# A gated attention and sparse feed-forward layer: ReLU and block marks kept in PSUM, softmax normalisation on GpSimd, and new instruction orders on four engines

## The chip, the cores and the metric

The kernel runs on one core of a Trainium2 chip. The metric is device time in microseconds (us) of one execution; lower is better. TensorE (PE) multiplies matrices, VectorE (DVE) and ScalarE (ACT) do element-wise work, GpSimd (POOL) does element-wise work on SBUF only, SyncE (SP) issues DMAs. The engines run side by side, each works through its own instruction list in order, and semaphores tie the lists together.

## The reference

The input `x` is 16 x 64 x 512; two samples (2 x 64 = 128 rows) make one tile, so there are eight tiles of 128 x 512. Cut to what matters:

```
n   = layernorm(x)                      # over the last axis
q,k,v = Wq n, Wk ctx, Wv ctx            # 64 x 64 weights
att = softmax(q^T k / 8)                # 512 x 64 per sample
x   = x + tanh(g_xattn) * (Wskip n + v att^T)
f   = layernorm(x)
inter = f c1^T c2^T                     # rank 16, 1792 columns
idx = argmax of inter in each block of 32 columns   (first maximum)
h   = relu(f . w1[idx])                 # one of 32 survives per block
out = x + tanh(g_ffn) * (h w2[idx])
```

The kernel does not gather rows of `w1` and `w2`. It computes all 1792 products, sets those that are not their block's first maximum to zero, and multiplies by all of `w2`.

## The kernel before, in words

**Precision.** Every fp32 operand of a product is split into a high part in the format of TensorE (`fp32r`) and a low part (value minus high part), and a product is three matmuls: hi x hi, hi x lo, lo x hi (`three_passes`, L336 to L339). So each weight chunk and each intermediate has a "high" step (a copy, on ACT) and a "low" step (a subtraction, on DVE or POOL): `w1_high`/`w1_low`, `w2_high`/`w2_low`, `hT_high`/`hT_low` and so on.

**Stages for a tile t.** Layernorm 1 (`mean`, `mean1`, `centre`, `rstd1_step`, `norm1`, `up_high`, `up_low`), `AV` (the keys' and values' products) with `AV_high` and `AV_low`, `energy`, `row_max`, `exps`, `inv_sums`, `normalise`, `turn_probs` (transposes), `PT_high`, `PT_low`, `xattn`, `x2_step` (residual and statistics), `rstd2_step`, `xf_step`, `turn_xf`, `xfT_high`, `xfT_low`, `low_rank` (times c1), `t_high`, `t_low`.

**Feed-forward.** Tiles go in pairs p = 0 to 3. The 14 chunks of 128 hidden columns form seven steps s for `HT(p,s)` (two chunks times `w1`, 24 matmuls into one of two PSUM banks `HT_ps`) and `down(p,s)` (times `w2`, 12 matmuls), and four groups g for `inter(t,g)` (512 columns, 256 in the last, into bank `in_ps[t % 2]`). On DVE, `find_max(t,g)` reduces each block and marks the maxima, and `scan(t,g)` turns the marks into numbers by which the first one is known; SP transposes these by DMA (`turn_first`) into `firstT`. `relu` (ACT) takes `HT_ps` into `h`, `mask(p,s)` (DVE) multiplies `h` by "firstT is 1", `hT_high` (ACT) and `hT_low` (POOL) split it for `down`.

**Orders.** All lists are written out by hand: a start for tiles 0 to 2, then a loop over p in which the attention of the tiles a = 2p+2 and b = 2p+3 runs ahead among the feed-forward steps of pair p. Pass p below means the time from `inter(2p,1)` to `inter(2p+2,1)`. In pass 0 the chunks of `w1` and `w2` are split too: `w1_low(0..7)` and all `w2_low` on POOL, `w1_low(8..13)` on DVE, the high parts on ACT. `keep_busy` are matmuls whose result is not used.

The lines that set who waits for whom around the change:

```python
pe.wait_ge(relu_ready, m - 1)        # HT, m = 7p+s: the bank is free when relu(m-2) has read it
pe.wait_ge(is_max_ready, c - 1)      # inter: the bank is free when find_max has read it
act.wait_ge(hT_lo_ready, m - 1)      # relu writes h[m % 2] after hT_low(m-2) has read it
dve.wait_ge(relu_ready, m + 1)       # mask
```

Of the kernel before, what the change touches and what calls it, by code (L numbers as in the profile page):

```python
# [5 lines left out]
def flamingo_gated_layer(  # L6
# [59 lines left out]
    with stack:  # L66
# [347 lines left out]
        def _(pool):  # L414
# [110 lines left out]

            for p in range(NP):
                a, b = 2 * p + 2, 2 * p + 3
                ahead = p < NP - 1
# [36 lines left out]
                if p == 0:
                    w2_low(8)
                    w2_low(9)
                if a + 2 < TILES:
# [795 lines left out]
```

## Time and profile before

| | us |
|---|---|
| median of 3 runs | 284.65 (284.33 to 285.06) |
| the profiled execution | 284.8 |
| its span, first to last instruction | 283.0 |
| PE busy | 237.8 |
| DVE busy | 187.3 |
| POOL busy | 121.1 |
| ACT busy | 119.5 |

A busy time counts the union of an engine's instructions; matmuls overlap, so a busy PE is not PE at its peak. The trace also gives the clock that TensorE was granted, as a share of its full 2.4 GHz. The program's end is set by a chain of waits that runs through several engines in the first half and through PE almost alone in the last quarter.

### The profile page before, as it was taken

To read this page: it belongs to the slowest core of one execution; us is meant where nothing else is said; L and a number is where in the kernel's file an instruction comes from. 1 tells how busy PE (TensorE), PEld (TensorE's weight loads), DVE (VectorE), ACT (ScalarE), POOL (GpSimd) and SP (SyncE) were. 2 spreads that over 40 slices of the span, in tenths; PEclk is the share of its full clock that TensorE was granted. 3 is DMA by queue.
4 is the path that set the end of the run, shared out by engine and by line. 5 is a ranking of instruction groups with operands and counts; after the bars stand their busy time and mean duration, and the time that the engine had idled before them with its cause. 6 is when DMAs were issued, how large, how long until landed. Compare 5 with 4: busy or idle time off the path is not lost.

```text
span 283.0 us, 3910 instructions
## 1 busy us (share of the span) xinstructions
PE 237.8 (84%) x1408; PEld 202.9 (72%) x1408; DVE 187.3 (66%) x305; ACT 119.5 (42%) x336; POOL 121.1 (43%) x133
## 2 busy tenths in 40 slices
PE   7778454969696765996899999995999999999995
PEld 3545254948585564885688988893888888988883
DVE  4988753537798775196479777563897765767532
ACT  3963265833919144326442644362445412212220
POOL 5873258086366476500752443106462321214050
PEclk9999996899899799899799999997999999999999
DMA  6999400010001000101100100120100100310102
GB/s 209 411 408 405 152 19 19 2 20 19 0 5 34 9 0 10 21 19 74 21 20 0 39 10 9 22 93 19 21 0 19 30 10 19 95 37 20 30 9 74
DMA packets 20931, 17.19 MB, mean 61 GB/s; under 512 B 16176, under 2 KB 16816, under 8 KB 20912
## 3 DMA queue, kind: packets, MB, share of 16 engines
q1 hardware_dynamic: 20480, 16.69, 18.6%
q10 hardware_dynamic: 432, 0.26, 0.3%
q8 instruction: 11, 0.18, 0.3%
q14 instruction: 8, 0.07, 0.1%
HBM read 11.17 MB, written 2.10 MB: 47 GB/s over the span
## 4 chain that ended last, share of the span: by engine, by line
PE 48%; DVE 24%; POOL 11%; ACT 8%; issue 4%; DMA 3%; DVEq 0%; ACTq 0%; POOLq 0%
PE ffn L337 8%; PE ffn L338 7%; PE ffn L339 7%; PE HT L337 5%; PE HT L338 5%; PE HT L339 5%; POOL w_lo L485 4%; DVE first L941 3%; POOL probs L463 2%; ACT probs L644 2%; DVE blk_max L929 2%; DVE h L954 2%; DVE is_max L931 2%; PE att L1137 2%; PE att L337 2%
## 5 line engine op out<-in xcount | busy, mean ns | idle before, releaser
L337 PE MATMUL HT<-xfT,w1T_hi 128*128 128x256 f32 x224 | 64.3, 287 | 0.0
L338 PE MATMUL HT<-xfT,w1T_hi 128*128 128x256 f32 x224 | 63.8, 285 | 0.0
L339 PE MATMUL HT<-xfT,w1T_lo 128*128 128x256 f32 x224 | 63.7, 284 | 0.0
L491 POOL TENSOR_TENSOR hT_lo<-h,hT_hi 128x512 fp32r<-128x512 f32 x28 | 37.8, 1353 | 56.3 <-ACT hT_hi L676 56.3
L337 PE MATMUL ffn<-w_hi,hT_hi 128*128 128x512 f32 x112 | 47.2, 421 | 8.5 <-POOL w_lo L485 8.1
L338 PE MATMUL ffn<-w_lo,hT_hi 128*128 128x512 f32 x112 | 46.0, 410 | 0.0
L339 PE MATMUL ffn<-w_hi,hT_lo 128*128 128x512 f32 x112 | 45.6, 407 | 0.0
L337 PEld LDWEIGHTS HT<-xfT,w1T_hi 128*128 128x128 f32 x224 | 43.3, 193 | 0.6
L338 PEld LDWEIGHTS HT<-xfT,w1T_hi 128*128 128x128 f32 x224 | 43.3, 193 | 0.4
L339 PEld LDWEIGHTS HT<-xfT,w1T_lo 128*128 128x128 f32 x224 | 43.2, 193 | 0.0
L941 DVE TENSOR_TENSOR_SCAN first<-doubling,is_max 128x512 bf16<-128x512 bf16 (+1 forms) x32 | 42.4, 1323 | 0.6
L667 ACT ACTIVATE h<-HT 128x512 f32<-128x512 f32 x28 | 16.8, 599 | 60.7 <-PE HT L339 47.0
L463 POOL TENSOR_TENSOR probs<-probs,inv_sum 128x512 f32<-128x512 f32 x12 | 15.0, 1261 | 56.0 <-DVE inv_sum L874 56.0
L954 DVE SCALAR_TENSOR_TENSOR h<-firstT,h 128x512 f32<-128x512 bf16 x28 | 23.5, 846 | 19.0 <-DMA firstT<-first 9.7
L337 PEld LDWEIGHTS ffn<-w_hi,hT_hi 128*128 128x128 f32 x112 | 22.1, 197 | 14.4 <-issue 8.8
L676 ACT ACTIVATE hT_hi<-h 128x512 fp32r<-128x512 f32 x28 | 17.8, 635 | 29.6 <-DVE h L954 20.6
L929 DVE TENSOR_REDUCE blk_max<-in 128x16 f32<-128x512 f32 (+1 forms) x32 | 19.7, 615 | 11.3 <-PE in L1190 11.2
L644 ACT ACTIVATE probs<-att,neg_max 128x128 f32<-128x128 f32 x56 | 19.7, 376 | 16.4 <-DVE neg_max L868 16.3
L339 PEld LDWEIGHTS ffn<-w_hi,hT_lo 128*128 128x128 f32 x112 | 22.1, 198 | 5.5
L338 PEld LDWEIGHTS ffn<-w_lo,hT_hi 128*128 128x128 f32 x112 | 22.2, 198 | 4.6
L931 DVE TENSOR_TENSOR is_max<-in,blk_max 128x512 bf16<-128x512 f32 (+1 forms) x32 | 20.0, 625 | 1.1
L1137 PE MATMUL att<-ident,probs 128*128 128x128 f32 x56 | 9.4, 303 | 11.4 <-POOL probs L463 10.5
(179 smaller groups left out, 418.5 us busy)
## 6 DMA issues: line engine op xcount, KB each, us to landing
w_raw<-in_w1T SPq DMA_DIRECT2D x7, 512.0 KB, 8.5
w_raw<-in_w SPq DMA_DIRECT2D x7, 512.0 KB, 15.3
out<-rows SPq DMA_DIRECT2D x7, 256.0 KB, 2.3
rows<-in_x SPq DMA_DIRECT2D x1, 1024.0 KB, 18.5
c_raw<-in_c2T SPq DMA_DIRECT2D x1, 640.0 KB, 9.5
rows<-in_x SPq DMA_DIRECT2D x2, 256.0 KB, 3.8
rows<-in_x SPq DMA_DIRECT2D x1, 512.0 KB, 10.3
firstT<-first SPq DMA_TRANSPOSE x32, 2.4
```

The lines of the kernel that those rows point to most:

```text
L337: nc.tensor.matmul(ps, lhs_hi, rhs_hi, start=start, stop=False)
L338: nc.tensor.matmul(ps, lhs_hi, rhs_lo, start=False, stop=False)
L339: return nc.tensor.matmul(ps, lhs_lo, rhs_hi, start=False, stop=stop)
L463: nc.gpsimd.tensor_tensor(pr, pr, inv_sum[:, cols].unsqueeze(2).to_broadcast([P, ND * PAIR // 2, M]), ALU.mult).then_inc(probs_ready, 1)
L491: nc.gpsimd.tensor_tensor(hT_lo[:, m % 2, :], h[:, m % 2, :], hT_hi[:, m % 2, :].bitcast(f32), ALU.subtract).then_inc(hT_lo_ready, 1)
L644: last = nc.scalar.activation(probs(t)[:, j, b, :], e_ps(t, half)[:, at:at + M], ACT.Exp, bias=neg_max[:, col:col + 1], accum_out=row_sum[ ...
L667: nc.scalar.activation(h[:, m % 2, :], HT_ps[m % 2][:], ACT.Relu).then_inc(relu_ready, 1)
L676: nc.scalar.activation(hT_hi[:, m % 2, :], h[:, m % 2, :], ACT.Copy).then_inc(hT_hi_ready, 1)
L929: nc.vector.tensor_reduce(blk_max[:, 0:w // BLK], blocks, AX.X, ALU.max).then_inc(blk_max_ready, 1)
L931: nc.vector.tensor_tensor(is_max[:, 0:w].rearrange("p (b i) -> p b i", i=BLK), blocks, blk_max[:, 0:w // BLK].unsqueeze(2).to_broadcast([P ...
L941: nc.vector.tensor_tensor_scan(first[:, n % FIRSTS, 0:w], doubling[:, 0:w], is_max[:, 0:w], 0.0, ALU.mult, ALU.add).then_inc(first_ready, 1)
L954: nc.vector.scalar_tensor_tensor(h[:, m % 2, :], flat(firstT[:, 2 * s:2 * s + 2, :]), 1.0, h[:, m % 2, :], ALU.is_equal, ALU.mult).then_in ...
```

## The change

- `relu` writes back into `HT_ps` and `mask` reads it from there and writes `h`. So `relu` no longer waits for `hT_low(m-2)`; `mask` does, and `HT(m)` waits for `mask(m-2)` instead of `relu(m-2)`.
- `find_max` writes its marks over `in_ps`, and `scan` reads them there. So `inter` and `low_rank` wait for the `scan` instead of `find_max`.
- `normalise` of tile 0 and of the second half of tile 1 goes from DVE to POOL, where the others are; the low part of c1 goes from DVE to POOL. `neg_max`, `row_sum` and `inv_sum` become double buffers.
- `AV(1)` is done like tile 0, in three passes for each product (6 matmuls for 4, and no additions on DVE afterwards).
- The start and pass 0 are now written out one by one on every engine, and the loop (p = 1 to 3) has new orders. The DMA list of SP stays.

```diff
 def relu(p, s):
     act.wait_ge(HT_done, m + 1)
-    if m >= 2:
-        act.wait_ge(hT_lo_ready, m - 1)
-    nc.scalar.activation(h[:, m % 2, :], HT_ps[m % 2][:], ACT.Relu).then_inc(relu_ready, 1)
+    nc.scalar.activation(HT_ps[m % 2][:], HT_ps[m % 2][:], ACT.Relu).then_inc(relu_ready, 1)
 def find_max(t, g):
-    nc.vector.tensor_tensor(is_max[:, 0:w].rearrange("p (b i) -> p b i", i=BLK), blocks,
-                            blk_max[:, 0:w // BLK].unsqueeze(2).to_broadcast([P, w // BLK, BLK]),
+    nc.vector.tensor_tensor(blocks, blocks, blk_max[:, 0:w // BLK].unsqueeze(2).to_broadcast([P, w // BLK, BLK]),
                             ALU.is_equal).then_inc(is_max_ready, 1)
 def scan(t, g):
-    nc.vector.tensor_tensor_scan(first[:, n % FIRSTS, 0:w], doubling[:, 0:w], is_max[:, 0:w], 0.0,
+    nc.vector.tensor_tensor_scan(first[:, n % FIRSTS, 0:w], doubling[:, 0:w], in_ps[n % 2][:, 0:w], 0.0,
                                  ALU.mult, ALU.add).then_inc(first_ready, 1)
 def mask(p, s):
+    if m >= 2:
+        dve.wait_ge(hT_lo_ready, m - 1)
-    nc.vector.scalar_tensor_tensor(h[:, m % 2, :], flat(firstT[...]), 1.0, h[:, m % 2, :],
+    nc.vector.scalar_tensor_tensor(h[:, m % 2, :], flat(firstT[...]), 1.0, HT_ps[m % 2][:],
                                    ALU.is_equal, ALU.mult).then_inc(h_ready, 1)
 HT:        - pe.wait_ge(relu_ready, m - 1)      + pe.wait_ge(h_ready, m - 1)
 inter:     - pe.wait_ge(is_max_ready, c - 1)    + pe.wait_ge(first_ready, c - 1)
 low_rank:  - is_max_ready                       + first_ready
 turn_probs - dve_probs_ready or probs_ready     + pe.wait_ge(probs_ready, t * 2 + half + 1)
 AV(1):
+    three_passes(ps[:, 0:M], G_hi[:], G_lo[:], ctx_hi(t), ctx_lo(t))
+    three_passes(v_ps(t)[:, 0:M], ctx_hi(t), ctx_lo(t), WT_hi[:, 0, :], WT_lo[:, 0, :]).then_inc(AV_done, 1)
```

The new orders, start and pass 0 (cut; one instruction list for each engine):

```
PE    ... xattn(1) turn_xf(0) keep_busy(4) keep_busy(4) low_rank(0) turn_xf(1) AV(2) inter(0,0) keep_busy(4)
      low_rank(1) inter(1,0) HT(0,0) HT(0,1) energy(2) inter(0,1) HT(0,2) inter(1,1) turn_probs(2,0) turn_probs(2,1)
      xattn(2) inter(0,2) HT(0,3) AV(3) down(0,0) down(0,1) turn_xf(2) HT(0,4) energy(3) low_rank(2) ...
POOL  ident WT_low x_rstd(0) x_rstd(1) ctx_low(1) w1_high(2) w1_high(3) up_low(1) w1_low(0) normalise(0,0) (0,1)
      w1_low(1) w1_low(2) normalise(1,0) (1,1) w1_low(3) zero t rstd2(0) w1_low(4) c1_low c2_low(0) rstd2(1) mean1(2)
      ctx_low(2) w1_low(5) w1_low(6) rstd1(2) c2_low(1) w1_low(7) mean1(3) up_low(2) ctx_low(3) w2_low(0)
      normalise(2,0) w2_low(1) normalise(2,1) w2_low(2) c2_low(2) rstd1(3) hT_low(0,0) w2_low(3) rstd2(2) hT_low(0,1)
      w2_low(4) (5) (6) up_low(3) hT_low(0,2) (0,3) normalise(3,0) (3,1) w2_low(7) (8) c2_low(3) ctx_low(4) hT_low(0,4)
      mean1(4) w2_low(9) rstd1(4) w2_low(10) (11) hT_low(0,5) rstd2(3) up_low(4) w2_low(12) (13) hT_low(0,6)
ACT   ... mean(2) xfT_high(0) t_high(0) xfT_high(1) ctx_high(3) c2_high(1) t_high(1) centre(2) norm1(2) mean(3)
      AV_high(2) up_high(2) w2_high(0) c2_high(2) relu(0,0) w2_high(1) w2_high(2) hT_high(0,0) exps(2,0) centre(3)
      exps(2,1) w1_high(8) PT_high(2,0) PT_high(2,1) relu(0,1) ...
DVE   ... row_max(1,1) PT_low(0,0) PT_low(0,1) inv_sums(1,0) (1,1) x2(0) PT_low(1,0) (1,1) xf(0) x2(1) xfT_low(0) xf(1)
      t_low(0) xfT_low(1) find_max(0,0) t_low(1) scan(0,0) choose(1,0) AV_low(2) mask(0,0) row_max(2,0) (2,1)
      inv_sums(2,0) choose(0,1) inv_sums(2,1) PT_low(2,0) (2,1) mask(0,1) x2(2) ...
```

The head of the loop, before and after (the rest of a pass is moved about in the same way):

```diff
 PE    - inter(2p,1) HT(p,2) turn_probs(a,0) turn_probs(a,1) inter(2p+1,1) down(p,0) xattn(a) HT(p,3) ...
       + inter(2p,1) inter(2p+1,1) HT(p,2) turn_probs(a,0) inter(2p,2) turn_probs(a,1) down(p,0) inter(2p+1,2) xattn(a) HT(p,3) ...
 DVE   - mask(p,0) mask(p,1) choose(2p,1) inv_sums(a,0) inv_sums(a,1) PT_low(a,0) PT_low(a,1) choose(2p+1,1) ...
       + mask(p,0) inv_sums(a,0) inv_sums(a,1) choose(2p,1) mask(p,1) choose(2p+1,1) PT_low(a,0) PT_low(a,1) choose(2p,2) mask(p,2) ...
 POOL  - normalise(a,0) normalise(a,1) hT_low(p,0) ctx_low(b) hT_low(p,1) ...
       + normalise(a,0) hT_low(p,0) normalise(a,1) ctx_low(b) mean1(b) rstd1(b) hT_low(p,1) hT_low(p,2) ...
```

## Rows read from the trace of the kernel before

**Rows 1.** Busy time by stretch: length, then PE, PEld, DVE, ACT, POOL, PE's clock, DMA.

```profile
35.69:53.02 17.33, 10.01 (x68) 9.81 (x66) 7.11 (x14) 10.42 (x34) 10.00 (x11) 0.80 0.08 15
53.02:128.38 75.36, 59.55 (x344) 51.27 (x343) 52.62 (x77) 35.24 (x90) 39.66 (x39) 0.93 0.08 18
128.38:187.91 59.53, 55.26 (x344) 48.64 (x343) 41.58 (x71) 26.50 (x80) 22.36 (x25) 0.97 0.10 25
187.91:244.70 56.79, 52.81 (x329) 46.95 (x327) 38.45 (x63) 20.93 (x61) 19.36 (x19) 0.97 0.10 23
244.70:279.81 35.11, 35.10 (x212) 30.77 (x210) 19.47 (x26) 7.90 (x13) 10.39 (x7) 1.00 0.13 31
```

**Rows 2.** Timeline of PE: start, length, instruction, [idle before it <- releaser].

```profile
38.52 0.40 PE L1190 MATMUL in<-c2T,t_parts 128*128 128x512 f32 x1
38.76 0.28 PE L1104 MATMUL att<-ctx_parts,G_hi 128*128 128x256 f32 x1
...
46.65 0.58 PE L337 MATMUL att<-A_parts,up_parts 128*128 128x256 f32 x1 [7.32 <-DVE v_parts L863]
...
194.60 0.48 PE L1137 MATMUL att<-ident,probs 128*128 128x128 f32 x1 [3.47 <-POOL probs L463]
```

**Rows 3.** Waits of the whole run: us in total, times, longest.

```profile
PE ffn L337 <- POOL w_lo L485: 8.1, 3, 3.2
```

**Rows 4.** Timelines of DVE and POOL ahead of the wait at 194.60.

```profile
190.08 0.69 DVE L954 SCALAR_TENSOR_TENSOR h<-firstT,h 128x512 f32<-128x512 bf16 x1 [2.25 <-ACT h L667]
...
192.13 1.23 DVE L941 TENSOR_TENSOR_SCAN first<-doubling,is_max 128x512 bf16<-128x512 bf16 x1
...
193.51 1.04 POOL L463 TENSOR_TENSOR probs<-probs,inv_sum 128x512 f32<-128x512 f32 x1 [14.44 <-DVE inv_sum L874]
```

**Rows 5.** Timelines of DVE and PE in the start.

```profile
19.03 1.70 DVE L882 TENSOR_TENSOR h<-h,inv_sum 128x512 f32<-128x512 f32 x1
...
21.25 0.89 DVE L996 TENSOR_TENSOR c1T_parts<-c_raw,c1T_parts 128x256 fp32r<-128x256 f32 x1
...
33.04 0.69 DVE L929 TENSOR_REDUCE blk_max<-in 128x16 f32<-128x512 f32 x1 [1.52 <-PE in L1190]
...
34.38 0.68 DVE L910 TENSOR_TENSOR xfT<-ffn,xfT 128x512 fp32r<-128x512 f32 x1
...
35.11 0.39 PE L1174 MATMUL in<-xfT,c1T_parts 128*128 128x256 f32 x1 [2.11 <-DVE xfT L910]
...
36.48 0.29 DVE L916 TENSOR_TENSOR t_parts<-in,t_parts 32x128 fp32r<-32x128 f32 x1 [0.29 <-ACT t_parts L660]
```

**Rows 6.** Timelines of ACT and POOL ahead of the wait at 46.65.

```profile
38.34 0.71 ACT L595 ACTIVATE centred<-centred,neg_mean 128x512 f32<-128x512 f32 x1
...
40.41 1.56 POOL L440 TENSOR_TENSOR rstd<-var_eps,minus_half 128x1 f32<-128x1 f32 x1
...
42.76 0.63 ACT L615 ACTIVATE up_parts<-up 128x512 fp32r<-128x512 f32 x1
...
43.91 0.26 ACT L626 ACTIVATE A_parts<-att 64x128 fp32r<-64x128 f32 x1
```

**Rows 7.** Timelines of POOL and DVE from 78.5 to 83.5 us.

```profile
78.58 2.54 POOL L485 TENSOR_TENSOR w_lo<-w_raw,w_hi 128x512 fp32r<-128x512 f32 x2
...
78.84 0.68 DVE L910 TENSOR_TENSOR xfT<-att,xfT 128x512 fp32r<-128x512 f32 x1
79.44 4.03 DVE L941 TENSOR_TENSOR_SCAN first<-doubling,is_max 128x512 bf16<-128x512 bf16 x1
...
81.09 1.29 POOL L491 TENSOR_TENSOR hT_lo<-h,hT_hi 128x512 fp32r<-128x512 f32 x1
```

**Rows 8.** Groups by line: busy us, mean ns of one, idle before.

```profile
L440 POOL TENSOR_TENSOR rstd<-var_eps,minus_half 128x1 f32<-128x1 f32 x6 | 6.2, 1033 | 0.5
```

**Rows 9.** Timelines of DVE and PE in pass 1: mask(1,2) and HT(1,4).

```profile
145.50 0.69 DVE L954 SCALAR_TENSOR_TENSOR h<-firstT,h 128x512 f32<-128x512 bf16 x1
...
150.14 0.36 PE L337 MATMUL HT<-xfT,w1T_hi 128*128 128x256 f32 x1
```

More of the change, by code:

```diff
@@ new lines, in _ @@
+            t_high(2)
+            c2_high(3)
+            exps(3, 1)
+            relu(0, 4)
+            w2_high(7)
+            w1_high(13)
+            ctx_high(4)
+            w2_high(8)
+            PT_high(3, 0)
+            w2_high(9)
+            PT_high(3, 1)
+            w2_high(10)
+            hT_high(0, 4)
+            relu(0, 5)
+            mean(4)
+            w2_high(11)
+            centre(4)
+            hT_high(0, 5)
+            relu(0, 6)
+            norm1(4)
+            AV_high(4)
@@ L746, in _ @@
+            w2_high(12)
+            xfT_high(3)
+            hT_high(0, 6)
+            up_high(4)
+            w2_high(13)
+            t_high(3)
+            exps(4, 0)
+            relu(1, 0)
+            exps(4, 1)
+            for p in range(1, NP):
                 a, b = 2 * p + 2, 2 * p + 3
-                ahead = p < NP - 1
+                hT_high(p, 0)
                 relu(p, 1)
-                hT_high(p, 0)
-                if ahead:
-                    ctx_high(b)
+                if p < NP - 1:
@@ new lines, in _ @@
+            choose(1, 1)
+            xf_step(2)
+            w1_low(8)
+            w1_low(9)
+            mask(0, 2)
+            mask(0, 3)
+            AV_low(3)
+            xfT_low(2)
+            find_max(0, 2)
+            scan(0, 2)
+            row_max(3, 0)
+            row_max(3, 1)
+            w1_low(10)
+            w1_low(11)
+            w1_low(12)
+            inv_sums(3, 0)
+            find_max(1, 2)
+            inv_sums(3, 1)
+            scan(1, 2)
+            t_low(2)
+            w1_low(13)
@@ new lines, in _ @@
+            PT_low(3, 0)
+            mask(0, 4)
+            PT_low(3, 1)
+            mask(0, 5)
+            choose(0, 3)
+            find_max(1, 3)
+            scan(1, 3)
+            x2_step(3)
+            xf_step(3)
+            mask(0, 6)
+            xfT_low(3)
+            AV_low(4)
+            t_low(3)
+            find_max(2, 0)
+            scan(2, 0)
+            find_max(3, 0)
+            scan(3, 0)
+            row_max(4, 0)
+            result(0)
+            result(1)
+            row_max(4, 1)
@@ new lines, in _ @@
+            turn_probs(2, 1)
+            xattn(2)
+            inter(0, 2)
+            HT(0, 3)
+            AV(3)
+            down(0, 0)
+            down(0, 1)
+            turn_xf(2)
+            HT(0, 4)
+            energy(3)
+            low_rank(2)
+            inter(1, 2)
+            down(0, 2)
+            HT(0, 5)
+            turn_probs(3, 0)
+            turn_probs(3, 1)
+            down(0, 3)
+            inter(0, 3)
+            HT(0, 6)
+            inter(1, 3)
+            xattn(3)
@@ L1270, in _ @@
+            down(0, 4)
+            AV(4)
+            inter(2, 0)
+            turn_xf(3)
+            down(0, 5)
+            low_rank(3)
+            HT(1, 0)
+            inter(3, 0)
+            energy(4)
+            down(0, 6)
+            HT(1, 1)
+            for p in range(1, NP):
                 a, b = 2 * p + 2, 2 * p + 3
-                ahead = p < NP - 1
                 inter(2 * p, 1)
+                inter(2 * p + 1, 1)
                 HT(p, 2)
-                if ahead:
+                if p < NP - 1:
@@ L1318, in _ @@
                     energy(a + 2)
-                if ahead:
+                if p < NP - 1:
                     HT(p + 1, 1)
```

574 lines of the change are left out of this document (313 added, 261 removed).

## The prediction

> **What bounds the kernel now.** I read first where PE, the engine with the longest busy time, stands idle, stretch by stretch [rows 1], then the waits of PE in the timeline [rows 2] and the table of waits [rows 3], and last the queues behind these waits [rows 4 to 6]. The first stretch begins with HT(0,0) at 35.69 us, the next three are passes 0 to 2, the last is pass 3. There PE is busy 35.10 of 35.11 us at full clock: PE is the bound and no order can help. In passes 1 and 2 PE is idle 59.53 - 55.26 = 4.3 and 56.79 - 52.81 = 4.0 us, and its mean clock falls short of 2.4 GHz by 3%, 1.8 and 1.7 us. So with no wait at full clock pass 1 is worth 55.26 - 1.8 = 53.5 us of PE work, pass 2 (no AV and no energy for a further tile) 52.81 - 1.7 = 51.1 us. Pass 0 has pass 1's PE work, but takes 75.36 us: 15.8 us idle, and 0.07 x 75.36 = 5.3 us lost at the lower clock that follows its waits. The stretch before it takes 17.33 us for two HT, one energy, one AV and an inter; one wait alone has 7.3 us of that [rows 2].
>
> So queues bound the kernel up to about 128 us, PE with one hole a pass up to 245 us, and PE alone after that. What can be won is the start, some 9 us before pass 0, some 20 us in pass 0, and 5 to 6 us in each of passes 1 and 2.
>
> For lengths on PE I use one pitch: an inter, 512 columns, takes from 38.52 to 38.76 [rows 2], 0.24 us. So an HT (24 matmuls of 256 columns) is 2.9 us, an energy 1.4, an xattn (nine of 512) 2.1, an AV 0.4.
>
> **The holes, and what the change does to each.**
>
> *Passes 1 and 2.* turn_probs(a) waits for the normalisation once in each pass, 3.47 us where the row stands [rows 2]. Behind it [rows 4]: inv_sums stands on DVE behind mask(p,1), which itself waited 2.25 us for its ReLU, and behind choose(2p,1), whose scan ends at 193.36; 0.15 us later POOL begins to normalise, two halves of 1.04 us. In the new list inv_sums stands right behind mask(p,0). It waits no more for what lies between 187.83 (190.08 less its wait) and 193.36: up to 5.5 us earlier, more than PE's wait. Also PE does inter(2p+1,1) and, between the halves, inter(2p,2) first; POOL's hT_low(p,0) between the halves, 1.29 us [rows 7], feeds down(p,0), which comes after both. I count the wait and its clock loss as gone and leave 0.3 us for seams: 53.8 and 51.4 us. If late exps hold inv_sums instead, half of the hole and its clock stays, 2.7 us a pass.
>
> *HT(0,0).* DVE loses normalise(1,1), 1.70 us, and c1's low part, 0.89 us, both in the chain ahead of tile 0's residual [rows 5]; they go to POOL, at 1.04 [rows 4] and, priced as on DVE, 0.89. POOL takes them in a list with pieces of w1 between, so I count 2.0 of 2.6 us as won. xfT_low(1) moves ahead of find_max(0,0), behind which it stood from 33.04 to 34.38: 1.3 us won. Against that, HT(0,0) is now queued behind inter(1,0), so behind t_low(1), which ended at 36.77, 1.66 us after low_rank(1) began at 35.11 [rows 5]; HT(0,0) began 0.58 us after it, and an inter takes 0.24: 1.3 us lost. Together 35.7 - 2.0 - 1.3 + 1.3 = 33.7 us.
>
> *Before pass 0.* energy(2) waits 7.32 us for AV_low(2) [rows 2]. From centre(2) at 38.34 to AV_high(2) at 43.91, 5.6 us pass [rows 6]. Of these, up_high and relu (42.76 to 43.91, 1.15 us) now come behind AV_high, rstd took 1.56 us, 0.5 above its mean [rows 8], and mean(3), priced as centre's 0.71, now comes in between: 5.6 - 1.15 - 0.5 + 0.7 = 4.6 us. From AV_high to energy stay 46.65 - 43.91 = 2.7 us. On PE, AV(2) moves ahead of inter(0,0), and HT(0,1) ahead of energy(2), so two HT cover the chain. It begins when t_high(1) frees ACT, as t_low(1) begins, at 33.7 - 0.24 - 0.29 = 33.2; energy(2) can begin at 33.2 + 4.6 + 2.7 = 40.5, and PE is through with HT(0,1) at 33.7 + 5.8 = 39.5. A wait of 1.0, energy 1.4: pass 0 begins at 41.9 us instead of 53.0. Without the two HT as cover it would begin at 47.7.
>
> *Pass 0.* Of the 15.8 us idle, 8.1 are waits for w2's low parts [rows 3]; the rest are the normalisation, xf and hT_low. POOL is not full, 39.7 of 75.4 us [rows 1]; it stands before an instruction that waits, with w2_low behind it. The new list deals out w2_low in single pieces. The work stays near 39.7 us, two thirds of 59. The first meeting, down(0,0): behind normalise(2,1) POOL has w2_low(2) 1.27 (half of 2.54), c2_low(2), priced the same, rstd1(3) 1.0 and hT_low(0,0) 1.29 [rows 7, 8], 4.8 us in all; PE has half of turn_probs, xattn(2) 2.1, an inter, HT(0,3) 2.9 and AV(3) 0.4, at least 5.6 us. In time by under 1 us, and the later meetings look alike. Two places remain where PE waits: turn_probs(2,1), since centre(3) stands on ACT between the two halves of exps(2) (between nothing and the 3.47 us of [rows 2]; I take 2.2, and 1.7 for the lower clock after it, as pass 2 lost), and turn_xf(3), behind rstd2(3) on POOL, between nothing and one POOL instruction, 1.29; I take 0.7. With 0.8 for the rest 53.5 + 2.2 + 1.7 + 0.7 + 0.8 = 58.9 us.
>
> **Marks and ReLU in PSUM.** Beside POOL's SBUF work some DVE instructions stretch: a scan took 4.03 us from 79.44, while POOL worked through two w2_low and an hT_low until 82.38; elsewhere it took 1.23. xfT_low, with one operand in PSUM, took 0.68 beside the same w2_low [rows 4, 7]. The new scan and mask have one operand in PSUM, so I take 1.23 and 0.69 for them always (bounds 1.23 and 4.03; xfT_low is the nearest row). No row has DVE or ACT writing PSUM: between no change and 0.1 us more (above the spread of 0.68 to 0.71 of this size here) I take none. The cover is DVE's idle time, 59.5 - 41.6 us in pass 1, and ACT's, 59.5 - 26.5 [rows 1]; without it 15 scans and masks would cost 1.5 us a pass.
>
> xf keeps its operands in SBUF and stands on the path four times up to the end of pass 0. The scan above was passed over twice when POOL went on to its next instruction. If an xf lets POOL finish one instruction, it waits at most 1.29 us, as in the chains above; if it is passed over like that scan, 2.6 us more, four times 10 us at most. I take the first.
>
> The Trainium skill's page "SBUF — State Buffer" (section "SBUF: two separate sides") describes an exclusive lock on a port pair shared by DVE and GpSimd, held for a whole instruction by the one that starts first. By that rule the rest of one POOL instruction is the longest wait, and the sum stays as it is; the row of 4.03 us does not agree, and by it the sum would be up to 256 us.
>
> **New waits.** HT(m) waits for mask(m-2), so for the turned marks; all of PE is queued behind it. In the old order mask(1,2) ended at 146.19 and HT(1,4) began at 150.14, 3.95 us later [rows 9]; choose(2p,2), two instructions of 0.69 and a scan, 2.6 us, now comes ahead of mask(p,2), which leaves 1.3 us. inter waits for a scan more, 1.23 us, with another inter or an HT in front of it. mask waits for hT_low(m-2) in relu's place, the same release one step later. I count none of the three.
>
> **Sum.** 41.9 + 58.9 + 53.8 + 51.4 + 35.1 = 241.1 us, and 283.0 - 279.8 = 3.2 after the last matmul: a span of 244.3. The profiled execution took 284.8 for its span of 283.0, so 1.8 on top: 246.1 us. It is 0.15 above the median of the runs, which I leave out. Less than 0.3% (0.85 us) can't be told from no change.
>
> **Rivals.**
>
> *Forecast* (0.58): the queues keep up, 238 to 252 us.
>
> *POOL stays the bound of pass 0* (0.20). If PE still waits the 8.1 us for w2's low parts [rows 3], in three waits with 1.5 us of lower clock each, that is 12.6 us more, 258.7 us. For it: slack under 1 us, and new work on POOL in the start. Against: POOL idles a third of the pass.
>
> *DVE's stretches remain* (0.09), PSUM operand or not, or xf is passed over: 10 us up to the end of pass 0, 256 us. For it the row of 4.03, against it xfT_low beside it.
>
> *The normalisation's hole only shrinks* (0.08), held by exps: 2.7 us in each of three passes, 254 us.
>
> *Slower* (0.05): HT is held by its mask, at HT(p,2) to HT(p+1,1), seven a pass. The gains are 38.5 us, so it decides from 1.8 us of wait for each of the 21 HT of passes 0 to 2, masks 5.8 us later against PE than in [rows 9]; at 2.5 us each the time is 299 us. For it: the 1.3 us left; against: DVE's 18 idle us in pass 1.
>
> **The numbers.** 246.1 us. The range goes from 238 (pass 0 without waits, 5.4 less, and the start and seams 2.7 better) to 259 (POOL as the bound) and leaves out a little under 2 in 10. Gains hold 0.95 of the chance, of which 0.02 may shrink to nothing: faster 0.93, same 0.02, slower 0.05.
>
> **What the profile will show.** Right: HT(0,0) near 34 us, HT(0,1) ahead of energy(2) and a wait near 1 us there, pass 0 of 57 to 62 us, passes 1 and 2 under 55 and 52.5 us with no wait of turn_probs, pass 3 of 35.1 us, scans near 1.23 us throughout. Wrong: waits of ffn for w_lo or hT_lo over 2 us in pass 0, HT that waits for DVE's mask, or scans stretched beside POOL.

## The result and the profile after

The changed kernel takes 241.64 us (median of 4 runs, 241.15 to 242.44) against 284.50 us for the kernel before on the same chip: ratio 0.8493, 95% interval 0.8464 to 0.8522, so 42.9 us faster. The forecast was 246.1 us with a range of 238 to 259. The profiled execution took 241.99 us for a span of 240.2, so 1.8 us lie around the span, as before.

The stretches of the changed kernel, cut as in [rows 1], with the start ahead of them: to HT(0,0), to pass 0, passes 0, 1, 2, and pass 3 up to the last matmul. The columns are those of [rows 1].

```profile
0.00:34.53 34.53, 28.02 (x129) 18.65 (x131) 21.18 (x48) 21.70 (x71) 25.36 (x39) 1.00 0.86 325
34.53:42.37 7.84, 7.32 (x61) 7.14 (x60) 6.30 (x12) 6.53 (x16) 6.49 (x9) 1.00 0.17 35
42.37:98.65 56.28, 53.65 (x344) 47.62 (x343) 47.05 (x80) 36.41 (x108) 38.76 (x40) 1.00 0.10 27
98.65:151.35 52.70, 52.70 (x344) 47.51 (x343) 39.26 (x71) 26.38 (x79) 19.67 (x25) 1.00 0.11 22
151.35:201.92 50.57, 50.57 (x328) 45.68 (x327) 35.97 (x63) 19.67 (x53) 16.98 (x19) 1.00 0.11 29
201.92:237.01 35.09, 35.09 (x212) 30.59 (x210) 18.07 (x26) 7.63 (x13) 9.06 (x7) 1.00 0.15 31
```

In passes 1, 2 and 3 PE is busy from end to end at full clock: no order of the lists can shorten them. Pass 0 has 2.6 us of idle PE left (15.8 before), the stretch ahead of it 0.5 us (7.3 before). The clock column, 0.80 to 0.97 before pass 3 in [rows 1], is 1.00 throughout this execution; the other three executions had mean clocks of 0.984 to 0.993.

From the table of PE's waits, the counterpart of [rows 3] (us in total, times, longest), the rows that the text uses; the others lie in the start:

```profile
PE att L1267 <- POOL probs L461: 2.0, 1, 2.0
...
PE HT L1364 <- DMA Wkq_raw<-in_Wkq: 0.7, 1, 0.7
PE att L335 <- DVE v_parts L953: 0.5, 1, 0.5
...
PE att L335 <- issue: 0.5, 1, 0.5
```

The 8.1 us for w2's low parts [rows 3] are gone, turn_probs waits once instead of in each of three passes, and the 7.32 us ahead of energy(2) [rows 2] have become 0.5. The two DVE instructions that now read PSUM, all of them (ns min/median/max):

```profile
L1024 DVE TENSOR_TENSOR_SCAN first<-doubling,in x32: 686/1220/1222, 34.2 to 226.8; 128x512 bf16<-128x512 bf16 x24, 128x256 bf16<-128x256 bf16 x8
...
L1039 DVE SCALAR_TENSOR_TENSOR h<-firstT,HT x28: 661/678/690, 41.1 to 229.9; 128x512 f32<-128x512 bf16 x28
```

No scan took longer than 1.222 us, while [rows 7] has one of 4.03; no mask took longer than 0.690 us.

### The profile page after: what moved, and what is told of

Its sections match the earlier page's. It is cut to its first block, busy times and chain, and to the rows that moved or that the text cites. A ratio compares the mean times of both kernels' runs of the same rounds, so it can differ in the third digit from the quotient of the medians.

```text
span 240.2 us, 3909 instructions
## 1 busy us (share of the span) xinstructions
PE 227.4 (95%) x1408; PEld 197.2 (82%) x1410; DVE 168.7 (70%) x298; ACT 118.3 (49%) x336; POOL 116.3 (48%) x137
## 4 chain that ended last, share of the span: by engine, by line
PE 84%; DVE 7%; ACT 2%; DMA 2%; POOL 2%; issue 1%; ACTq 0%; DVEq 0%
PE ffn L335 11%; PE ffn L337 11%; PE ffn L336 11%; PE HT L336 10%; PE HT L335 10%; PE HT L337 10%; PE att L1267 3%; PE att L335 2%; PE in L1320 2%; PE att L337 2%; PE att L336 2%; DMA WT_raw<-in_WvsT 2%; PE in L1304 2%; PE att L1279 1%; PE att L1284 1%
## 5 line engine op out<-in xcount | busy, mean ns | idle before, releaser
L335 PE MATMUL HT<-xfT,w1T_hi 128*128 128x256 f32 x224 | 62.8, 280 | 0.0
L336 PE MATMUL HT<-xfT,w1T_hi 128*128 128x256 f32 x224 | 62.6, 280 | 0.0
L494 POOL TENSOR_TENSOR hT_lo<-h,hT_hi 128x512 fp32r<-128x512 f32 x28 | 36.2, 1294 | 47.7 <-ACT hT_hi L708 47.7
L335 PE MATMUL ffn<-w_hi,hT_hi 128*128 128x512 f32 x112 | 44.9, 401 | 0.0
L336 PE MATMUL ffn<-w_lo,hT_hi 128*128 128x512 f32 x112 | 44.1, 394 | 0.0
L335 PEld LDWEIGHTS HT<-xfT,w1T_hi 128*128 128x128 f32 x224 | 42.0, 188 | 0.7 <-DVE h L1039 0.2
L336 PEld LDWEIGHTS HT<-xfT,w1T_hi 128*128 128x128 f32 x224 | 42.1, 188 | 0.6
L1024 DVE TENSOR_TENSOR_SCAN first<-doubling,in 128x512 bf16<-128x512 bf16 (+1 forms) x32 | 34.7, 1085 | 0.9
L699 ACT ACTIVATE HT<-HT 128x512 f32<-128x512 f32 x28 | 16.3, 589 | 20.8 <-PE HT L337 20.8
L1039 DVE SCALAR_TENSOR_TENSOR h<-firstT,HT 128x512 f32<-128x512 bf16 x28 | 18.9, 677 | 10.0 <-ACT HT L699 6.3
L1015 DVE TENSOR_TENSOR in<-in,blk_max 128x512 f32<-128x512 f32 (+1 forms) x32 | 20.3, 633 | 1.1
L488 POOL TENSOR_TENSOR w_lo<-w_raw,w_hi 128x512 fp32r<-128x512 f32 x14 | 19.3, 1390 | 1.9 <-ACT w_hi L716 1.9
```

Source lines behind the costliest of these rows:

```text
L335: nc.tensor.matmul(ps, lhs_hi, rhs_hi, start=start, stop=False)
L336: nc.tensor.matmul(ps, lhs_hi, rhs_lo, start=False, stop=False)
L488: nc.gpsimd.tensor_tensor(w2_lo[:, k, :], w2_raw[:, k, :], w2_hi[:, k, :].bitcast(f32), ALU.subtract).then_inc(w2_lo_ready, 1)
L494: nc.gpsimd.tensor_tensor(hT_lo[:, m % 2, :], h[:, m % 2, :], hT_hi[:, m % 2, :].bitcast(f32), ALU.subtract).then_inc(hT_lo_ready, 1)
L699: nc.scalar.activation(HT_ps[m % 2][:], HT_ps[m % 2][:], ACT.Relu).then_inc(relu_ready, 1)
L1015: nc.vector.tensor_tensor(blocks, blocks, blk_max[:, 0:w // BLK].unsqueeze(2).to_broadcast([P, w // BLK, BLK]), ALU.is_equal).then_inc(is_ ...
```

## The experiments

Twelve kernels were run, each timed against the kernel before. The runs of the kernel before reach from 279.8 to 286.2 us on some of the chips, so a ratio there is known to about 1% only. The kernels ran on several chips, so medians are compared across chips too. Where less matters I compare lengths inside the profiles, of which there is one for each kernel. The measure is the stretch from HT(0,0) to HT(1,2), which holds all of pass 0: 64.59 us in the changed kernel, and 64.53 and 64.58 in two kernels with the same lists from there on. What follows it, up to the last HT, takes 126.5 us in every kernel that has the changed loop and its marks in PSUM, and the start varies by itself: HT(0,0) begins between 33.44 and 35.83 us in nine profiled executions that have the same lists up to there.

| kernel | median us | ratio, 95% interval | HT(0,0) at | HT(0,0) to HT(1,2) |
|---|---|---|---|---|
| changed | 241.64 | 0.8493 [0.8464, 0.8522] | 34.53 | 64.59 |
| old orders, PSUM only | 280.05 | 0.9846 [0.9779, 0.9913] | 35.41 | |
| changed, ReLU and marks in SBUF | 253.42 | 0.8914 [0.8858, 0.8971] | 35.83 | 72.06 |
| changed, ReLU in SBUF | 243.57 | 0.8644 [0.8553, 0.8734] | 34.71 | 65.31 |
| changed, marks in SBUF | 246.62 | 0.8759 [0.8615, 0.8903] | 34.02 | 69.71 |
| old start and pass 0, new loop, PSUM | 267.90 | 0.9404 [0.9322, 0.9486] | 36.58 | |
| new start and pass 0, old loop, PSUM | 253.87 | 0.8938 [0.8889, 0.8988] | 34.47 | |
| changed, energy(2) before HT(0,1) | 244.25 | 0.8681 [0.8589, 0.8772] | 33.44 | 67.39 |
| changed, normalisation and c1 on DVE | 249.06 | 0.8826 [0.8713, 0.8939] | 41.75 | 64.58 |
| changed, normalisation on DVE | 244.37 | 0.8640 [0.8569, 0.8712] | 36.85 | 64.53 |
| changed, centre(3) moved | 242.37 | 0.8573 [0.8528, 0.8617] | 33.63 | 64.39 |
| three queues opened | 241.74 | 0.8554 [0.8502, 0.8606] | 33.57 | 63.07 |
| three more moves | 240.46 | 0.8518 [0.8467, 0.8568] | 33.74 | 62.84 |

### What PSUM alone is worth, and what the orders are worth without it

The kernel before, with only ReLU, marks, scan, mask and their waits changed:

```diff
-    nc.scalar.activation(h[:, m % 2, :], HT_ps[m % 2][:], ACT.Relu)
+    nc.scalar.activation(HT_ps[m % 2][:], HT_ps[m % 2][:], ACT.Relu)
-    scan reads is_max (SBUF), mask reads and writes h (SBUF)
+    scan reads in_ps (PSUM), mask reads HT_ps (PSUM) and writes h
```

> Old orders on all engines, only the ReLU and the marks in PSUM, with the new waits that this brings (HT on mask, inter and low_rank on the scan). Theory of the prediction (the gain is in the orders): scans and masks fall to 1.23 and 0.69 us, which is worth at most the 2.8 us of one stretched scan and some of the others in pass 0; the holes of turn_probs in passes 1 and 2 stay at about 3.5 us. 279 to 284 us. Rival (the shared port of DVE and GpSimd is what held the queues): passes 0 to 2 shrink by themselves, 15 us or more, under 270 us. Second rival (the new wait of HT for the mask costs in the old orders, where the slack of HT(p,2) is small): over 285 us.

It took 280.05 us, 4.4 us (0.9 to 2.2%) less than before, as the first theory had it; both rivals fall. Its scans are as short as in the changed kernel, mean 1083 ns, but the long waits of PE are still there:

```profile
PE att L1136 <- POOL probs L463: 9.9, 5, 3.5
PE ffn L337 <- POOL w_lo L485: 7.9, 3, 2.9
PE att L337 <- DVE v_parts L861: 6.3, 1, 6.3
```

The opposite kernel has the new orders, with ReLU and the marks back in SBUF and their old waits:

> New orders, but the ReLU goes to h and the marks go to a bf16 tile in SBUF, as before, with the old waits (relu on hT_low, HT on relu, inter and low_rank on find_max). Theory of the prediction: the orders carry the gain; scans and masks stretch again beside GpSimd and ReLU waits for hT_low, mostly in pass 0: 3 to 7 us more than the changed kernel, 244 to 249 us. Rival (PSUM carries it): 15 us or more on top, over 256 us.

It took 253.42 us, between what the two theories gave: the rest of the change is worth 31.0 us without PSUM, and PSUM (with the waits that go with it) is worth 11.8 us on top, nearly three times what it is worth within the old orders. The 31.0 us are called the new orders here; what `AV(1)`'s new form and the double buffers have of them was not separated. Two kernels split the 11.8 us.

```diff
 first kernel: ReLU writes h, mask reads h; relu waits for hT_low(m-2), HT(m) for relu(m-2)
 second kernel: is_equal writes is_max, scan reads is_max; inter and low_rank wait for is_max_ready
```

> The changed kernel with ReLU alone put back: it writes h in SBUF, the mask reads and writes h there, ReLU waits for hT_low(m-2) and HT(m) for ReLU(m-2); the marks of the maxima stay in PSUM. With both parts back the kernel took 253.4 us against 241.6, so 11.8 us are to be split. Theory one: the wait does it. ScalarE stands in its queue at ReLU until POOL has made hT_low(m-2), with exps and PT_high behind it; then most of the loss is here, 249 to 253 us. Theory two: contention does it. The scan (32 of them) is the longest DVE instruction with two operands in SBUF and stretches beside POOL; then this run takes 244 to 247 us and the other most of the loss.

> The changed kernel with the marks alone put back: is_equal writes is_max in SBUF, the scan reads both operands from SBUF, inter and low_rank wait for is_max as in the old kernel; ReLU stays in PSUM. Theory one (ReLU's wait for hT_low holds ScalarE): little is lost here, 242 to 245 us, though scans stretch. Theory two (scans stretch beside POOL): most of the 11.8 us is here, 248 to 253 us, with a mean scan near the old kernel's 1323 ns instead of 1085 ns and the longest over 2.5 us.

The stretch from HT(0,0) to HT(1,2) with ReLU back, with the marks back, and with both:

```profile
34.71:100.02 65.31, 61.20 (x405) 55.08 (x404) 55.87 (x93) 43.53 (x125) 46.64 (x48) 1.00 0.13 27
```

```profile
34.02:103.73 69.71, 62.20 (x405) 55.16 (x404) 57.98 (x93) 43.68 (x125) 49.71 (x48) 1.00 0.10 25
```

```profile
35.83:107.89 72.06, 63.29 (x406) 56.08 (x404) 62.47 (x90) 42.75 (x121) 49.02 (x47) 0.98 0.09 22
```

Against 64.59 us these are 0.7, 5.1 and 7.5 us more. The times, 243.57 and 246.62 us, lie just outside what theory two gave, but of the two parts the marks cost far more, so theory one falls. In the kernel with the marks back, `inter` and `low_rank` wait for an earlier step than in the changed one, so its new wait is not the cause; its scans take 1341 ns in the mean (1085 in the changed kernel), the longest 2.10 us, not over 2.5. POOL pays too: in this stretch DVE is busy 57.98 us instead of 53.50 and POOL 49.71 instead of 45.72. PE stands idle 69.71 - 62.20 = 7.5 us instead of 3.2: turn_probs 3.3 us instead of 2.0, energy(2) 1.1 instead of 0.5, and new waits for a w2_low (1.1) and for a mask (0.9). How a stretched scan reaches PE can be read in the kernel with the marks back, on DVE, then POOL, then PE:

```profile
45.72 2.10 DVE L1026 TENSOR_TENSOR_SCAN first<-doubling,is_max 128x512 bf16<-128x512 bf16 x1
47.74 0.15 DVE L965 RECIPROCAL inv_sum<-row_sum 128x4 f32<-128x4 f32 x1
...
45.46 1.28 POOL L489 TENSOR_TENSOR w_lo<-w_raw,w_hi 128x512 fp32r<-128x512 f32 x1
47.97 1.04 POOL L462 TENSOR_TENSOR probs<-probs,inv_sum 128x512 f32<-128x512 f32 x1 [1.23 <-DVE inv_sum L965]
...
49.07 0.66 PE L1269 MATMUL att<-ident,probs 128*128 128x128 f32 x4 [2.71 <-POOL probs L462]
```

The scan starts 0.26 us after a w2_low on POOL, which has 1.02 us left, and takes 0.9 us longer than a free one; the reciprocal queued behind it, POOL's normalisation and PE's turn_probs(2,1) all move by about that, and PE's wait is 2.71 us instead of 1.98. Here the new order, with inv_sums behind a scan, makes the stretch count. The later stretch adds 0.7 us with the marks back (127.19 us) and 2.7 us with both (129.26). The sum over both stretches is 0.8 and 5.8 us for the parts and 10.2 us for both together, so 3.6 us of it come only when both parts are back; whether stretched masks or ReLU's wait for hT_low make these, no run separates. 1.3 us more of that kernel lie in its start. The longest mask there, on DVE, and the end of what POOL did beside it:

```profile
82.56 4.20 DVE L1041 SCALAR_TENSOR_TENSOR h<-firstT,h 128x512 f32<-128x512 bf16 x1 [0.68 <-ACT h L702]
...
84.92 1.29 POOL L489 TENSOR_TENSOR w_lo<-w_raw,w_hi 128x512 fp32r<-128x512 f32 x1
86.55 0.26 POOL L435 TENSOR_TENSOR var_eps<-square_sum,over_n 128x1 f32<-128x1 f32 x1 [0.34 <-ACT up L634]
```

POOL went through five instructions without a gap from 82.40 to 86.21 us; the mask, 0.69 us of work, ended 0.55 us after the last of them.

### Which orders do what

Two kernels with PSUM in both take one half of the new lists each: the old start and pass 0 with the new loop, and the new start and pass 0 with the old loop.

> ReLU and marks in PSUM; start and pass 0 in the old orders, passes 1 to 3 in the new ones. Theory: passes 1 and 2 take 52.7 and 50.6 us as in the changed kernel, 13 us less than before, and the rest stays but for what PSUM alone gives in pass 0 (0 to 5 us): 267 to 272 us. Rival (the passes only fall into place because the new pass 0 hands over earlier): the first hole of turn_probs stays, 3 to 5 us more, 272 to 276 us.

> ReLU and marks in PSUM; start and pass 0 in the new orders, passes 1 to 3 in the old ones. Theory: pass 1 begins near 98.7 us as in the changed kernel, passes 1 and 2 take 59.5 and 56.8 us as before, with a hole of 3.5 us each at turn_probs: 241.6 + 13 = 254.7 us. Rival (PSUM alone closes part of the holes, since ReLU no longer waits for hT_low and mask(p,1) comes earlier): 246 to 251 us.

Both times lie where the theories had them and outside the rivals' ranges. Passes 1 and 2, with the new loop and with the old one:

```profile
122.62:176.18 53.56, 53.08 (x345) 47.44 (x344) 39.33 (x72) 27.68 (x87) 19.78 (x25) 1.00 0.10 24
176.18:226.74 50.56, 50.56 (x328) 45.68 (x327) 35.95 (x63) 19.68 (x53) 16.97 (x19) 1.00 0.11 29
```

```profile
98.92:156.67 57.75, 54.78 (x344) 48.50 (x343) 39.75 (x71) 25.60 (x72) 19.93 (x25) 0.97 0.09 23
156.67:213.08 56.41, 52.52 (x329) 46.85 (x327) 36.76 (x63) 21.06 (x61) 16.91 (x19) 0.97 0.09 23
```

Under the old loop turn_probs waits again, before each half, and the clock column falls to 0.97; under the new loop neither is there. The longer of the two waits in pass 1 and in pass 2:

```profile
104.43 0.66 PE L1321 MATMUL att<-ident,probs 128*128 128x128 f32 x4 [2.29 <-POOL probs L461]
...
163.44 0.66 PE L1321 MATMUL att<-ident,probs 128*128 128x128 f32 x4 [3.55 <-POOL probs L461]
```

The theory had 3.5 us for both; the first is shorter, and pass 1 takes 57.75 us instead of 59.5. The new loop is worth 280.05 - 267.90 = 12.2 us (the four runs with the new loop alone reach from 265.44 to 269.56), the new start and pass 0 280.05 - 253.87 = 26.2 us, and with PSUM's 4.4 us the three make 42.8 of the 42.9 us. Taken in this order they add up, to within the 1 to 2 us by which such runs differ; taken last, PSUM has 11.8 us.

### HT(0,1) as cover

```diff
-HT(0, 0); HT(0, 1); energy(2)
+HT(0, 0); energy(2); HT(0, 1)
```

> The changed kernel with two steps of PE's start exchanged: energy(2) before HT(0, 1). The prediction counted HT(0, 1) as cover for the chain that leads to energy(2). If that is worth its length to the end: energy(2) still starts near 40.9 us, with 3.4 us of wait ahead of it instead of 0.5, pass 0 begins 2.9 us later and the kernel takes about 244.5 us. Rival: tile 2's attention sets the end there, so PE that comes later only eats up the 1.98 us for which turn_probs(2, 1) waits: that step starts near 49.1 us instead of 48.24 and the kernel takes about 242.5 us.

HT(1,2) comes 2.8 us later after HT(0,0), near the length that the prediction counted. But half of the rival is right too: turn_probs(2,1) waits 0.57 us instead of 1.98 and so takes 1.4 us of the 2.9 back. PE's idle time in the stretch grows by 1.5 us only (4.65 instead of 3.15); the other 1.3 us are busy time (62.74 instead of 61.44). The windows show where these come from: the hole, energy(2), then HT(0,1) with what follows it.

```profile
36.40:39.75 3.35, 0.00 (x0) 0.03 (x1) 2.21 (x7) 3.30 (x9) 2.99 (x5) 1.00 0.22 42
39.75:41.90 2.15, 2.15 (x12) 2.15 (x13) 1.38 (x2) 1.93 (x6) 1.57 (x2) 0.64 0.00 0
41.90:45.80 3.90, 3.90 (x27) 3.89 (x26) 0.87 (x2) 3.87 (x20) 2.30 (x2) 0.76 0.00 0
```

After a wait of 3.43 us PE was granted a mean clock of 0.64 and then 0.76 of 2.4 GHz, part of the time at 1.2: by these means 0.36 x 2.15 + 0.24 x 3.90 = 1.7 us lost, a little more than the 1.3. So the cover came out at its length by two halves, of which the prediction had counted neither the clock nor what turn_probs gave back.

### Normalisation and c1 back on DVE

```diff
 DVE   + normalise(0,0) (0,1) (1,1), + c1_low ahead of x2_step(0), in their old places
       (PT_low(0,0) and (0,1) with them, as before)
 POOL  - normalise(0,0) (0,1) (1,1), - c1_low
```

> The changed kernel with normalise(0, 0), (0, 1), (1, 1) and the low part of c1 back on VectorE, in their old places of its list, and taken out of GpSimd's. The prediction counted 2.0 us as won at HT(0, 0) by moving them: by that HT(0, 0) starts near 36.5 us instead of 34.53 and the kernel takes about 243.6 us. Rival, from the rows of the two traces: tile 0's residual stood at 22.23 us before and at 22.05 after, so the move won 0.2 us there, and the 1.2 us by which HT(0, 0) came earlier are xfT_low(1)'s place in the list: HT(0, 0) starts within 0.5 us of 34.53 and the time is 241.6 to 242.2 us.

Neither theory held: HT(0,0) at 41.75 us, 7.2 us late. On DVE and ACT, then PE:

```profile
27.61 0.42 DVE L974 TENSOR_TENSOR c1T_parts<-c_raw,c1T_parts 128x256 fp32r<-128x256 f32 x1 [3.19 <-ACT c1T_parts L747]
27.95 0.74 DVE L986 SCALAR_TENSOR_TENSOR rows<-att,tanh_g,rows 128x512 f32<-128x512 f32 x1
...
27.16 0.42 ACT L747 ACTIVATE c1T_parts<-c_raw 128x256 fp32r<-128x256 f32 x1
...
30.49 0.80 PE L336 MATMUL ffn<-xfT,WT 128*128 128x512 f32 x1 [3.56 <-DVE hT_lo L979]
```

The new list of ACT has c1_high late, behind PT_high(1). That is harmless while c1's low part is on POOL; back on DVE, ahead of tile 0's residual, it holds DVE for 3.19 us and PE for 3.56. A second kernel left c1 on POOL:

> The run before (normalise and c1's low part back on VectorE: HT(0, 0) at 41.75 us, 7.2 us late) with c1's low part left on GpSimd, so that only normalise(0, 0), (0, 1), (1, 1) are back on VectorE. In that run two waits stood in VectorE's list: 3.19 us for c1_high, which comes late in ScalarE's new list, and PT_low(0, 1) behind normalise(1, 1), for which PE waited 0.89 us. Theory one: c1's place makes most of the loss; HT(0, 0) starts between 34.5 and 36.5 us and the kernel takes 242 to 244 us, of which up to 1.7 us is normalise(1, 1) ahead of PT_low(0, 1). Theory two: the three normalisations in VectorE's list make most of it; HT(0, 0) starts after 38 us and the kernel takes over 245.5 us.

HT(0,0) came at 36.85 us, 0.35 outside theory one's bound, the time 0.4 above it: c1's place makes 4.9 of the 7.2 us, the normalisation up to 2.3; since the start varies by itself, both are known to about 1 us. The starts of this kernel and of the one with both parts in SBUF, whose lists up to here are the changed ones:

```profile
0.00:36.85 36.85, 29.21 (x130) 19.27 (x131) 23.40 (x51) 21.62 (x71) 22.83 (x36) 0.86 0.80 304
```

```profile
0.00:35.83 35.83, 29.21 (x130) 19.40 (x131) 21.06 (x48) 21.79 (x71) 25.43 (x39) 0.86 0.81 313
```

At the same mean clock of 0.86 the normalisation on DVE costs 1.0 us, against the changed kernel's own profile 2.3. How much of that 1.3 us is chance of the clock is not settled.

### The last wait, and a faster version

The longest wait left is turn_probs(2,1), 1.98 us. The prediction put it down to centre(3) on ACT, between the halves of exps(2).

```diff
-exps(2, 0); centre(3); exps(2, 1)
+exps(2, 0); exps(2, 1); centre(3)
```

> The changed kernel with one ScalarE instruction group moved: centre(3) comes behind exps(2, 1) instead of between the two halves. Changed kernel: 241.6 us, and turn_probs(2, 1) waits 1.98 us until 48.24. Theory of the prediction: centre(3) on ACT is what makes the second half late, it takes 1.40 us there (43.97 to 45.37), so turn_probs(2, 1) starts near 46.8 and the kernel takes about 240.2 us. Rival, read from the changed kernel's queues: inv_sums(2, 1) is queued on DVE behind the scan that ends at 46.87, 0.02 us before it ran, so the half is late by DVE's order anyway; turn_probs(2, 1) stays within 0.2 us of 48.24 and the time within 0.3 us of 241.6.

The stretch shrinks by 0.20 us, from 64.59 to 64.39, where the theory had 1.4. So the rival was right on the half; the time, 242.37 us on another chip, lies 0.7 us above 241.64 and so outside its 0.3, which the stretch does not explain. The rows of this kernel, DVE, POOL, PE:

```profile
44.71 1.22 DVE L1024 TENSOR_TENSOR_SCAN first<-doubling,in 128x512 bf16<-128x512 bf16 x1
45.85 0.15 DVE L964 RECIPROCAL inv_sum<-row_sum 128x4 f32<-128x4 f32 x1
...
46.08 1.04 POOL L461 TENSOR_TENSOR probs<-probs,inv_sum 128x512 f32<-128x512 f32 x1 [0.35 <-DVE inv_sum L964]
...
47.17 0.66 PE L1267 MATMUL att<-ident,probs 128*128 128x128 f32 x4 [1.84 <-POOL probs L461]
```

The exps come earlier, but the reciprocal still stands behind the scan. So the next kernel opens all three queues:

```diff
 ACT   -exps(2,0) centre(3) exps(2,1) w1_high(8) PT_high(2,0) PT_high(2,1) relu(0,1) w2_high(3) relu(0,2)
       +exps(2,0) exps(2,1) relu(0,1) w1_high(8) PT_high(2,0) PT_high(2,1) relu(0,2) centre(3) w2_high(3)
 DVE   -inv_sums(2,0) choose(0,1) inv_sums(2,1)
       +inv_sums(2,0) find_max(0,1) inv_sums(2,1) scan(0,1)
 POOL  -normalise(2,0) w2_low(1) normalise(2,1)
       +w2_low(1) normalise(2,0) normalise(2,1)
```

> The same move of centre(3), now behind PT_high(2, 1), with the queues behind it opened as well: inv_sums(2, 1) between find_max(0, 1) and its scan on DVE, w2_low(1) ahead of normalise(2, 0) on POOL (into 1.93 us in which POOL stood idle), relu(0, 1) and relu(0, 2) ahead of centre(3) on ACT. If ACT, DVE and POOL each held the half: exps end near 45.3, the reciprocal near 45.6, normalisation to 46.9, so turn_probs(2, 1) near 46.9 instead of 48.24, xattn(2) 1.3 us earlier, and 240.3 us. Rival: PE only meets its next wait (energy(3), whose up_low is on POOL behind three w2_low, or PT_low(2, 0)), and the time stays within 0.3 us of the run with centre(3) alone.

```profile
44.54 0.18 DVE L964 RECIPROCAL inv_sum<-row_sum 128x4 f32<-128x4 f32 x1
44.66 1.22 DVE L1024 TENSOR_TENSOR_SCAN first<-doubling,in 128x512 bf16<-128x512 bf16 x1
...
44.80 1.04 POOL L461 TENSOR_TENSOR probs<-probs,inv_sum 128x512 f32<-128x512 f32 x1 [0.36 <-DVE inv_sum L964]
...
45.89 0.66 PE L1268 MATMUL att<-ident,probs 128*128 128x128 f32 x4 [0.61 <-POOL probs L461]
```

The reciprocal is now ahead of the scan and the wait is 0.61 us. The stretch is 63.07 us, 1.5 less, and the 126.53 us behind it are unchanged, so the gain is kept to the end. The last kernel adds three moves:

```diff
 ACT   -norm1(2) mean(3) AV_high(2) up_high(2) w2_high(0) c2_high(2) relu(0,0)
       +norm1(2) AV_high(2) up_high(2) mean(3) relu(0,0) w2_high(0) c2_high(2)
       (w2_high(2) goes behind relu(0,1), w1_high(8) behind centre(3))
 POOL  -mean1(3) up_low(2) ... w2_low(6) up_low(3)
       +up_low(2) mean1(3) ... up_low(3) w2_low(6)
```

> The run before with three more reorderings: AV_high(2) and up_high(2) ahead of mean(3) on ACT, relu(0, 0) ahead of the pieces of w2 there, up_low(2) ahead of mean1(3) on POOL, and up_low(3) ahead of w2_low(6). Waits of the changed kernel that these should shorten: energy(2) 0.52 us and energy(3) 0.49 us; turn_probs(2, 1) near 46.0. If they all go, pass 0 loses about 3 us and the kernel takes 238.6 to 239.2 us. Rival: only turn_probs(2, 1) is still a wait on PE's path, and the time is that of the run before, near 240.3 us.

The waits of energy(2) and energy(3) are gone, yet the stretch is only 0.23 us shorter, because turn_probs(2,1) still waits 0.74 us and low_rank(2) 0.39 us for a scan, which energy(3)'s wait had covered. On one chip the last three kernels took 242.37, 241.74 and 240.46 us, six runs each, which spread over 2 to 3 us in each kernel. The last is the fastest that was run; the interval of its ratio overlaps with that of the changed kernel, which was timed on another chip, so that it is faster than the changed kernel rests on the 1.75 us in the profile and on the order of these three medians.

## Why the prediction was right, point by point

The span was forecast at 244.3 us and is 240.2. The differences by its terms: HT(0,0) +0.8, from there to pass 0 -0.4, pass 0 -2.6, pass 1 -1.1, pass 2 -0.8, pass 3 and the tail nothing. The mechanism was right: the holes closed where it said they would, and none of its three signs of being wrong came to more than 0.2 us. Pass 0 fell 0.7 us below the 57 to 62 us named as a sign of being right.

- **Passes 1 and 2.** The mechanism is shown: the old loop brings the holes and the lower clock back. The lengths, 53.8 and 51.4 us, were too long: the floors worked out from [rows 1] were 53.5 and 51.1 us, and PE busy without a gap takes 52.70 and 50.57, so the lower clock had cost the old passes some 2.6 and 2.2 us, not the 1.8 and 1.7 taken from the clock column; the 0.3 us for seams did not arise.
- **HT(0,0).** 33.7 was forecast, 34.53 came, 0.72 of it a DMA that PE waited for at 5.11 us. Five executions with the same start, no such wait and a mean clock of 0.95 or more in it lie between 33.44 and 34.02. The time came out near the forecast, but in part by luck, since two terms were wrong in opposite ways. The 2.0 us for the moved instructions were to come ahead of tile 0's residual. It began 0.2 us earlier, before and after:

```profile
22.23 0.75 DVE L892 SCALAR_TENSOR_TENSOR rows<-att,tanh_g,rows 128x512 f32<-128x512 f32 x1
```

```profile
22.05 0.75 DVE L976 SCALAR_TENSOR_TENSOR rows<-att,tanh_g,rows 128x512 f32<-128x512 f32 x1 [0.99 <-PE att L1284]
```

In the five executions it began at 20.97 to 21.55, so the term was 0.2 to 1.3 us: DVE, freed of its work, now stands 0.99 us waiting for PE's xattn(0). And from the residual to HT(0,0) 12.5 us pass in each of them, 1.0 less than the 13.5 before, where the prediction had 1.3 won and 1.3 lost. Moved back into the new lists, the instructions cost more than they had won: normalisation 1.0 to 2.3 us, and c1's part, priced at its own 0.89 us, 4.9, since ACT's new list makes c1_high late.
- **Before pass 0.** energy(2) was to begin 6.8 us after HT(0,0) and began 6.3 us after it, with a wait of 0.5 us instead of 1.0. HT(0,1) as cover measured 2.8 us, near the length of an HT, 1.5 of it as idle time and 1.3 through the clock.
- **Pass 0.** 58.9 us forecast, 56.28 measured. The wait of turn_probs(2,1), taken as 2.2, is 1.98; its cause was named only in part, since DVE's and POOL's lists held it as firmly as centre(3). The step that was mis-sized is the 1.7 us for a lower clock after it: the clock stayed at 1.00. That is a matter of the execution. In the kernel with the new start and pass 0 and the old loop, whose lists are the same up to here, PE waited the same 1.98 us and was then granted a mean clock of 0.59 until the next inter, 4.16 us later; its xattn ran at one matmul in 0.43 us. First that kernel, then the changed one, where a matmul takes 0.23 us:

```profile
48.18 0.93 PE L1321 MATMUL att<-ident,probs 128*128 128x128 f32 x4 [1.98 <-POOL probs L461]
...
50.62 0.63 PE L1334 MATMUL att<-PT_parts,v_parts 128*128 128x512 f32 x1
51.05 0.63 PE L1333 MATMUL att<-PT_parts,v_parts 128*128 128x512 f32 x1
```

```profile
48.24 0.66 PE L1267 MATMUL att<-ident,probs 128*128 128x128 f32 x4 [1.98 <-POOL probs L461]
...
48.98 0.40 PE L336 MATMUL att<-up_parts,WT 128*128 128x512 f32 x1
49.21 0.40 PE L337 MATMUL att<-up_parts,WT 128*128 128x512 f32 x1
```

PE was 1.3 us behind at that inter (4.16 instead of 2.84 us after the wait), yet pass 0 took 56.61 us there, only 0.3 more: of what a lower clock takes, PE's later waits (the 0.5 us of energy(3) is gone) gave most back. So the term was too large even where the clock fell. turn_xf(3), 0.7, waits under 0.1 us, and of the 0.8 us for the rest energy(3) takes 0.5.
- **PSUM.** The durations were right, 1.22 us and 0.68 us throughout, and nothing for the writing was right too: ReLU takes 589 ns in the mean into PSUM and 599 into SBUF, a block's marks 0.70 and 0.69 us. The rival in which DVE's stretches remain was priced at 256 us by bounding xf and scans; with both parts in SBUF the kernel takes 253.4, so without PSUM the new orders would have given 11.8 us back. That xf would wait for one POOL instruction at most held: the eight take 0.52 to 1.21 us (0.53 to 1.52 before). But for other SBUF instructions the bound is not one POOL instruction: the mask of 4.20 us was passed over by several, as the scan of [rows 7]. The Trainium skill's page "SBUF — State Buffer" (section "SBUF: two separate sides") says that of a DVE instruction with two SBUF inputs and a GpSimd instruction that reads SBUF, whichever starts first has the shared port pair for the whole instruction. By that rule a DVE instruction waits for the rest of one POOL instruction: the scan of 2.10 us agrees (0.9 us longer, with 1.02 of 1.28 us left on POOL), the mask of 4.20 us does not.
- **The other rivals.** No ffn matmul waits for w_lo; with the old pass 0 the 7.9 us were still there, so it is the new pass 0 that removes them; with the marks in SBUF one of 1.1 us comes back. No HT waits for a mask in the changed kernel, but for 0.2 us of one weight load; with the marks in SBUF one did, 0.91 us.

## What to carry to other kernels

When several lists change together, ask of each moved instruction which other list it now depends on: an instruction of 0.9 us cost 4.9 us when its producer had become late. A wait seldom has one cause; follow it back through every queue, because opening one of three gained 0.2 us and all three 1.5. A contended instruction costs by what is queued behind it, so take it out of contention before tightening the order around it.

## What the runs showed of the hardware

The length of PE's wait alone did not say what clock follows. After 1.98 us it stayed at 1.00 in the changed kernel and fell to 0.59 over 4.2 us in the one with the old loop; after 2.71 us it stayed at 1.00 with the marks back, after 2.84 us with both parts back it fell, to 0.50 for a stretch of 2 us; after 3.43 us it was 0.64 and 0.76 over the next 6 us. In the start the mean clock differed between executions of the same lists, 0.86 to 1.00. The two with the lowest, 0.86 and 0.90, have the latest HT(0,0), 35.83 and 34.71 us; among the others, 33.44 to 34.53, the clock does not order them. A normalisation of 128x512 took 0.69 us on DVE with POOL idle beside it, 1.70 us in [rows 5], and 1.04 us in the mean on POOL (1.23 with the marks in SBUF). With all operands in SBUF a mask took up to 4.20 us and a scan up to 4.03 [rows 7], beside POOL instructions that followed one another without a gap; with one operand in PSUM neither exceeded its median by more than 0.02 us.
